# Attention values as the left operand in column tiles of 32, the result already turned, and the loop over pairs written out

## The diff under test

The values' block-diagonal matrix (now 32 columns for two heads, without the ones) becomes the left operand and the transposed probabilities the right one. The result of a block is 32 partitions of PSUM by 128 rows, so that four blocks fill 128 partitions and the tile comes out turned. The sums come from a second product of each block with `sumbd`, blocks of ones, and so stand beside every element. VectorE takes the reciprocal of all 256 columns and multiplies straight into `oT`; the transposes of the tile and ScalarE's copy are gone. On every engine the loop over pairs is written out in place of a hardware loop.

```diff
...
 PAIRS = H // 2
-VW = 2 * (E + 1)
+VW = 2 * E
 X, FF = 8, 1024
...
                 out.append(("norm", 2 * l + 1, (n - 2 - first) // JT, (n - 2 - first) % JT))
-            if n > first:
-                out.append(("turn_out", n - 1))
             if n < last:
...
             out.extend(between.get(n - first, []))
-        out.append(("turn_out", last))
         out.append(("norm", 2 * l + 1, PAIR - 1, JT - 2))
...
 
-TURN = {s: n for n, s in enumerate(x for x in ORDER if x[0] in ("turn", "turn_out", "logits", "ranks"))}
+TURN = {s: n for n, s in enumerate(x for x in ORDER if x[0] in ("turn", "logits", "ranks"))}
 
...
         halfneg = sb("halfneg", [P, 1])
+        sumbd = sb("sumbd", [P, VW])
         fstat = sb("fstat", [P, TILES, 6])
...
 
-            with sp.Fori(0, B // PAIR - 1) as i:
+            for i in range(B // PAIR - 1):
                 write_out(i)
...
             pool.wait_ge(keys_out, PRE_KEYS * B)
-            with pool.Fori(0, B // PAIR) as i:
+            for i in range(B // PAIR):
                 def norm(k, g, j):
...
 
-            act.wait_ge(pre_step, 3)
+            act.wait_ge(pre_step, 4)
             for m in range(PRE_VALS):
...
                     half = slice(q * S, (q + 1) * S)
-                    to = vbd[half, m * PAIRS:(m + 1) * PAIRS, q * (E + 1):q * (E + 1) + E]
+                    to = vbd[half, m * PAIRS:(m + 1) * PAIRS, q * E:(q + 1) * E]
                     frm = pre_banks[m % PRE_KEYS][half, 0:D].rearrange("s (a q d) -> s a q d", q=2, d=E)[:, :, q, :]
...
             act.wait_ge(ld_small, 16)
-            act.wait_ge(pre_step, 3 + 2 + 1)
-            with act.Fori(0, B // PAIR) as i:
+            act.wait_ge(pre_step, 4 + 2 + 1)
+            for i in range(B // PAIR):
                 def copy_turned(n, to, width):
...
                     copy_turned(TURN["turn", k, g, h], xnT[:, g, :, 1 + 2 * h * P:1 + 2 * (h + 1) * P], 2 * D)
-
-                def turn_out(n):
-                    copy_turned(TURN["turn_out", n], oT[:, n % 2, :, :], D)
 
...
 
-                stage_of({"turned": keep_turned, "turn_out": turn_out, "queries": queries, "exp": exp, "turn_probs": turn_probs,
+                stage_of({"turned": keep_turned, "queries": queries, "exp": exp, "turn_probs": turn_probs,
                           "before": before, "key": key, "gate": gate, "logits": logits, "choose": choose,
...
             pe.wait_ge(ld_wr, 16)
-            with pe.Fori(0, B // PAIR) as i:
+            for i in range(B // PAIR):
 
...
                     wait_free("o")
-                    for a in range(PAIRS):
-                        if a % (PAIRS // C) == 0:
-                            pe.wait_ge(pt_out.sem, pt_out.value(i, n * C + a // (PAIRS // C) + 1))
-                        mm = pe.matmul(ps_o[:, a * VW:(a + 1) * VW], probsT[:, a, :],
-                                       vbd[:, bass.ds((i * PAIR + g) * PAIRS + (l * B * PAIRS + a), 1), :].rearrange("p a w -> p (a w)"),
-                                       start=True, stop=True)
+                    for c in range(C):
+                        pe.wait_ge(pt_out.sem, pt_out.value(i, n * C + c + 1))
+                        for what in range(2):
+                            for m in range(PAIRS // C):
+                                a = c * PAIRS // C + m
+                                at = (what * C + c) * P
+                                left = sumbd[:, :] if what else vbd[:, (l * B + i * PAIR + g) * PAIRS + a, :]
+                                mm = pe.matmul(ps_o[m * VW:(m + 1) * VW, at:at + P], left, probsT[:, a, :],
+                                               start=True, stop=True, skip_group_check=True)
                     mm.then_inc(pv_done.sem, 1)
...
 
-                def turn_out(n):
-                    pe.wait_ge(on_done.sem, on_done.value(i, n + 1))
-                    transposed(TURN["turn_out", n], [onorm])
-
                 def project(n):
                     l = n // ATT
-                    pe.wait_ge(turn_read.sem, turn_read.value(i, TURN["turn_out", n] + 1))
+                    pe.wait_ge(on_done.sem, on_done.value(i, n + 1))
                     wait_free("w")
...
                 stage_of({"turn": turn, "queries": queries, "scores": scores, "turn_probs": turn_probs, "values": values,
-                          "turn_out": turn_out, "project": project, "key": key, "gate": gate, "value": value,
+                          "project": project, "key": key, "gate": gate, "value": value,
                           "logits": logits, "ranks": ranked})
...
             dve.wait_ge(pre_step, done[0])
+            dve.memset(sumbd[:, :], 0.0).then_inc(pre_step, 1)
+            done[0] += 1
+            dve.wait_ge(pre_step, done[0])
             for q in range(2):
-                col = q * (E + 1) + E
-                dve.memset(vbd[q * S:(q + 1) * S, :, col:col + 1], 1.0).then_inc(pre_step, 1)
+                dve.memset(sumbd[q * S:(q + 1) * S, q * E:(q + 1) * E], 1.0).then_inc(pre_step, 1)
                 done[0] += 1
...
 
-            with dve.Fori(0, B // PAIR) as i:
+            for i in range(B // PAIR):
                 links[0] = 0
...
                     dve.wait_ge(pv_done.sem, pv_done.value(i, n + 1))
-                    sums = ps_o[:, 0:PAIRS * VW].rearrange("p (h w) -> p h w", h=H)
-                    link(i, dve.reciprocal(rsum[:, :], sums[:, :, E]))
-                    dve.tensor_tensor(onorm[:, :].rearrange("p (h e) -> p h e", h=H), sums[:, :, 0:E],
-                                      rsum[:, :].unsqueeze(2).to_broadcast([P, H, E]), ALU.mult).then_inc(on_done.sem, 1)
+                    link(i, dve.reciprocal(onorm[:, :], ps_o[:, C * P:2 * C * P]))
+                    dve.tensor_tensor(oT[:, n % 2, :, :].rearrange("p c t -> p (c t)"), ps_o[:, 0:C * P], onorm[:, :],
+                                      ALU.mult).then_inc(on_done.sem, 1)
 
...
                     t = n % ATT
```

## The computation

```python
# x: (4, 512, 256), context k = v: (4, 64, 256), H = E = 16
qh = (layernorm(x) @ Wq.T + bq).reshape(B, L, H, E)
kh = (k @ Wk.T + bk).reshape(B, S, H, E)
vh = (v @ Wv.T + bv).reshape(B, S, H, E)
scores = einsum('blhe,bshe->bhls', qh, kh) * tau + delta
a = softmax(scores / sqrt(E), axis=-1)
out = einsum('bhls,bshd->blhd', a, vh).reshape(B, L, D)
x = x + out @ Wo.T + bo
...
x = x + gated_layer(layernorm(x))
...
x = x + moe(layernorm(x))    # 8 experts, top 2
```

## The kernel as it stood

| | |
|---|---|
| time, median of 3 runs | 740.63 us (739.48 to 743.67) |
| span of the profiled execution | 738.7 us |
| PE busy | 653.8 us (89%), 3669 instructions |
| PEld busy | 499.3 us (68%), 3670 instructions |
| DVE busy | 360.1 us (49%) |
| ACT busy | 275.3 us (37%) |
| POOL busy | 162.3 us (22%) |
| chain that ended last | PE 81%, DVE 6%, issue 4%, DMA 3%, POOL 3%, ACT 1% |
| on the chain, `ps_o` L792 (values) | 8% |

### Profiler output for the unedited kernel

How to read it: one execution, slowest core, us unless ns; L and a number is a source line. 1 busy time by engine, 2 the same in 40 slices (tenths; PEclk the granted TensorE clock), 3 DMA queues, 4 the chain that set the end, 5 groups by cost and what they waited for, 6 DMA issues and landing times.

```text
span 738.7 us, 14707 instructions
## 1 busy us (share of the span) xinstructions
PE 653.8 (89%) x3669; PEld 499.3 (68%) x3670; DVE 360.1 (49%) x1038; ACT 275.3 (37%) x638; POOL 162.3 (22%) x209
## 2 busy tenths in 40 slices
PE   4999988999828999799993199999999999999992
PEld 3556665566613666555672188989999899999982
DVE  4556754666543665646666233443434334343430
ACT  0443543433213345424431044344353444434440
POOL 1401023210173011411104401211212122121211
PEclk9899999999857999999996589999999999999997
DMA  9999940000120000000006285121221212212121
GB/s 227 340 335 335 361 145 0 1 1 0 58 99 20 1 1 0 1 0 1 1 1 221 81 262 137 29 41 31 36 36 29 43 29 36 36 30 41 29 29 14
DMA packets 49027, 57.57 MB, mean 78 GB/s; under 512 B 3168, under 2 KB 45664, under 8 KB 48992
## 3 DMA queue, kind: packets, MB, share of 16 engines
q1 hardware_dynamic: 41136, 47.57, 20.9%
q0 software_dynamic: 7152, 9.38, 7.8%
q10 hardware_dynamic: 704, 0.19, 0.1%
HBM read 27.54 MB, written 29.57 MB: 77 GB/s over the span
## 4 chain that ended last, share of the span: by engine, by line
PE 81%; DVE 6%; issue 4%; DMA 3%; POOL 3%; ACT 1%; SPq 0%; DVEq 0%; ACTq 0%; POOLq 0%
PE ps_w L900 19%; PE ps_s L889 10%; PE ps_p L889 10%; PE ps_o L792 8%; PE ps_s L768 8%; PE ps_p L783 4%; PE ps_w L807 4%; PE ps_s L770 3%; PE ps_t L739 3%; POOL routed_rows L540 2%; PE ps_p L831 2%; PE ps_w L752 2%; PE ps_o L752 2%; PE ps_t L875 1%; DMA experts<-in_mats 1%
## 5 line engine op out<-in xcount | busy, mean ns | idle before, releaser
L900 PE MATMUL ps_w<-experts,probsT 128*128 x624 | 145.1, 385 | 0.0
L900 PEld LDWEIGHTS ps_w<-experts,probsT 128*128 128x128 f32 x624 | 115.3, 190 | 18.8 <-issue 0.2
L553 POOL DMA_INDIRECT out_x<-onorm,slot_tok x39 | 65.4, 1677 | 247.9 <-DVEq L1215 247.9
L1195 DVE COPY x<-experts 128x512 f32 x156 | 64.4, 453 | 47.7 <-PE ps_s L889 29.7
L889 PEld LDWEIGHTS ps_s<-oT,x 128*128 128x128 f32 x624 | 77.3, 195 | 4.1 <-ACT probsT L671 1.3
L889 PE MATMUL ps_s<-oT,x 128*128 128x128 f32 x624 | 77.9, 279 | 1.6 <-ACT oT L660 1.6
L889 PE MATMUL ps_p<-oT,x 128*128 128x128 f32 x624 | 77.2, 277 | 0.0
L603 ACT ACTIVATE probs<-experts 128x512 f32<-128x512 f32 x64 | 40.3, 630 | 92.4 <-DVE experts L1034 92.4
L889 PEld LDWEIGHTS ps_p<-oT,x 128*128 128x128 f32 x624 | 74.0, 195 | 0.0
L517 POOL TENSOR_SCALAR veps<-mv 128x1 f32<-128x1 f32 x48 | 12.3, 257 | 279.9 <-DVE mv L1010 239.8
L768 PE MATMUL ps_s<-experts 128*128 128x512 f32 x128 | 71.6, 642 | 0.0
(11 more groups left out here) (171 smaller groups left out, 795.3 us busy)
## 6 DMA issues: line engine op xcount, KB each, us to landing
routed_rows<-empty SPq DMA_DIRECT2D x1, 17550.0 KB, 68.6
experts<-in_w SPq DMA_DIRECT2D x16, 1024.0 KB, 11.2
xn<-routed_rows SPq DMA_DIRECT2D x39, 130.0 KB
x<-in_x SPq DMA_DIRECT2D x2, 1024.0 KB, 11.3
out_x<-x SPq DMA_DIRECT2D x2, 1024.0 KB, 5.0
experts<-in_mats SPq DMA_DIRECT2D x1, 1536.0 KB, 14.3
experts<-in_mats SPq DMA_DIRECT2D x1, 768.0 KB, 8.2
out_x<-onorm,slot_tok POOLq DMA_INDIRECT x39, 3.9
```

The costliest lines, as they stand in the source:

```text
L553: pool.indirect_dma_start(out=out, out_offset=bass.IndirectOffsetOnAxis(ap=slot_tok[:, 0:1], axis=0), in_=ysb[:, :], in_offset=None, compu ...
L900: pe.matmul(ps_w[:, 0:D], hidT[:, k, :], experts[:, bass.ds(e * EW + (C * FF + k * D), D)], start=False, stop=(k == KF - 1)).then_inc(y_pa ...
L1195: dve.tensor_copy(w1s[:, :, at:at + QK * P], frm[:, :, at:at + QK * P]).then_inc(w1_ready, 1)
```

## A guess before measuring

The prediction took TensorE as the limit in the attention stages. About -5 us from TensorE's tiles, -2 from ScalarE's copy leaving the chain at stage ends and -3 from written-out loops led to 730 us, range 710 to 770.

## Timing with the edit

The edit cost 0.93% of the run time.

The changed kernel takes 747.40 us (746.57 to 748.85, 6 runs), beside 741.02 us for the kernel before (738.11 to 743.67, 6 runs). The ratio is 1.0093, with a 95% interval of 1.0063 to 1.0123: it became slower by 0.9%. The profiled execution has a span of 747.1 us.

What follows compares the result with a forecast made beforehand.

Steps and rivals of the forecast that it cites:

- a term that was put at nothing: In each attention tile, VectorE's reciprocal grows from 16 to 256 elements, off the path; no time given.
- The slack: In the attention stages VectorE and ScalarE have slack; only TensorE's work and stage-end hand-overs can move the end; no size.
- TensorE's term: Per attention tile, values 2.0 us against 1.90, two transposes of 0.27 us gone: -0.17 us, over 32 tiles -5.
- all four quarters at once: Values products on TensorE: pitch of 0.05 to 0.06 per instruction, 1.8 us or less a tile, some 720 us in all.
- The strongest way to the other side: Values products: quarters do not overlap, each tile pays 1.2 us more, 39 in all, about 775 us; slower has chance 0.32.
- The loops: Written-out loops save register work for addresses and waits, mostly hidden outside the start of the second pass: about -3 us.

## Looking back

### Why the prediction was wrong

**The main cause.** The change made the kernel slower because VectorE's reciprocal grew from 16 to 256 columns, from 0.26 to 1.75 us for each of 32 tiles. With that reciprocal alone back at 16 columns (most divisors left out), the changed kernel took 711.71 us beside 743.51 for the kernel before, a ratio of 0.9584. With the reciprocal alone widened to 256 columns, the kernel before took 767.65 us, a ratio of 1.0345. Each of these differences is larger than that of the change itself, which took 747.40 beside 741.02 us, a ratio of 1.0093.

**The step that failed.** The forecast was 730 us, so faster; the kernel became slower. That 747.40 lies within the stated 710 to 770 us is luck: the only way to a longer time that the forecast named was quarters of TensorE's columns that do not overlap, and they do. The step that failed is a term that was put at nothing. The forecast put the reciprocal aside in one sentence: it grows from 16 to 256 elements, off the path. It named no duration for this, and said that VectorE has slack without a row that shows how much. Two things were wrong.

1. The size. In the kernel before the instruction took 256 ns for 16 columns, and a product of 256 columns on the same engine took 424 ns. A reciprocal of 256 columns takes 1747 ns, so it costs (1747 - 256) / 240 = 6.2 ns for each further column.
2. The slack. In a tile VectorE does, in a fixed order, two reductions and two subtractions of the next tile's scores, then reciprocal, product, residual sum, statistics; it then waits 1.18 us for POOL's `rstd` and normalises before the next tile's reduction. With the narrow reciprocal that ring takes 6.10 us, against 6.85 us of TensorE in the kernel before. So only 0.75 us was to spare, and 1.5 were added: 7.60 us a tile. The kernel before with the wide reciprocal shows the same sum: 32 times (1.49 - 0.75) is 24 us, and it took 24.1 us more. TensorE then waits for the exponentials of probabilities, which wait for VectorE. The wait for POOL does not count as busy, so a busy share does not show how full this ring is. One tile of the kernel before, from reciprocal to reciprocal, with one of VectorE's waits for TensorE:

```profile
256.30 0.26 DVE L1040 RECIPROCAL rsum<-ps_o 128x16 f32<-128x16 f32 x1
...
257.45 0.42 DVE L1047 TENSOR_TENSOR x<-x,ps_w 128x256 f32 x1 [0.44 <-PE ps_w L808]
...
263.15 0.26 DVE L1040 RECIPROCAL rsum<-ps_o 128x16 f32<-128x16 f32 x1
```

The Trainium skill, in "VectorE: DVE Perf Modes", section "First, the fixed hardware budget", says that the reciprocal is done by iterative divide operations with a repeat count of 8. The section gives no cost. An estimate from it takes 8 times a plain operation's time for each column: in the kernel before VectorE's subtraction of 512 columns took 691 ns and its product of 256 took 424, (691 - 424) / 256 = 1.04 ns for each further column, so 240 more columns would be 2.0 us more for a tile. The traces show 1.49 us, so 6 times rather than 8, and either number asks for a place in the sum.

**TensorE's term was too small.** The forecast reasoned that the two passes of a product share a quarter of the columns, let neighbouring products overlap only in part and put a tile's values at 2.0 us, with 1.90 before; even its case of all four quarters at once had up to 1.8. They took 1.01 us: in the trace the instructions start four at a time, with 0.109 us from one four to the next. Which pass and which quarter each of them is, the trace does not record. Put into one quarter, the same products took 3.62 us and the kernel 787.92 us, so the overlap is what gains. The strongest way to the other side that was named, quarters one after another at 3.4 us and 775 us in all, is near that run but does not describe the change. The Trainium skill, in "TensorEngine Tiling (Array Packing)", section "Theoretical Speedup", gives up to 4 times for 32 columns; the trace agrees, with 3.62 / 1.01 = 3.6.

**Where TensorE's gain went.** Counted from the start of one instruction to the start of the next, a tile's values fell from 1.81 to 1.01 us on TensorE and its transposes from 0.22 to nothing, 1.02 in all, so it could have done a tile in about 5.83 us instead of 6.85. With the narrow reciprocal the tile takes 6.10: the ring of VectorE and POOL already holds back 0.27. With the wide one, at 7.60 us, all of it is gone.

**The loops.** Writing them out was worth 9.2 us by itself (734.26 beside 743.51 us), where the forecast had 3. In the two profiled executions, 6.1 us apart, 3.3 us are a stretch late in the first pass that ran less at the lower clock, and 2.5 us lie in the gated layer of the second pass: 0.8 us of a shorter wait of TensorE for VectorE and 1.7 us of products that ran at the higher clock. Why the clock differs was not found. It is also not shown that this gain is whole in the changed kernel, whose clock between 180 and 200 us was 0.81.

**The sum, from ratios.** Loops 0.9876; column tiles without the wide reciprocal 0.9584 / 0.9876 = 0.970; wide reciprocal 1.0093 / 0.9584 = 1.053, the last from runs on two occasions, each against the kernel before. At 741 us these are about -9, -22 and +38. No run had the column tiles with the hardware loops, so their share is a quotient and was not measured by itself. The reciprocal's 32 times 1.49 us would be 48; about ten of that do not appear. Counted from one tile's reciprocal to the next, with the wide and with the narrow one, the first interval of each pass takes 5.4 us either way, the stretch from the first attention's last tile to the second's first 41.1 us either way, and the stretch between the passes 0.5 us more; within the attentions the other intervals grow by 1.1 to 1.7 us. The chance of 0.32 for slower had only quarters that do not overlap behind it, and so a cause that did not occur.

### What to carry to other kernels

When an operation on an engine with slack grows, price it at its new size and on the ring that it belongs to: the time from one tile's first instruction on that engine to the next tile's, waits for small answers of other engines included, and not the busy share. A layout that repeats sums so that no broadcast is needed also repeats the division: here each of the 16 sums of a row stood on 16 partitions, and every partition had 256 values to invert in place of 16. A way to invert each sum once and keep the column tiles would have to be found; none was run. Small products pay when neighbouring ones go to different quarters of the columns, and their gain is only worth what the next slowest ring leaves.

### What the runs showed of the hardware

- VectorE's reciprocal took 256 ns for 16 float32 columns read from PSUM and 1747 ns for 256, with distinct sums or with 16 sums repeated alike (1751 ns), 4.1 times a product of the same 256 columns (424 ns).
- 32 float32 instructions of 32 weight columns and 128 moving columns took 1.01 us over four quarters of the columns and 3.62 us in one. Over four quarters they started in groups of four, one group each 0.109 us; in one quarter one instruction started each 0.109 us.
- The same instructions late in the first pass ran partly at the lower clock with the hardware loop (mean 0.84 between 180 and 200 us, 14.62 us) and less so with the loops written out (0.92, 11.32 us).
